# A mixture-of-experts block computed only for the chosen pairs of token and expert

**Profiler page.** One profiled execution on the slowest core, in us unless ns is written; L12 is line 12 of the kernel. 1 busy time (PEld: TensorE's weight loads), 2 busy tenths in 40 slices (PEclk: granted clock), 3 DMA queues, 4 the chain that ended last, 5 costly groups with the idle time before them and its releaser, 6 DMA issues.

```text
span 166.2 us, 3416 instructions
## 1 busy us (share of the span) xinstructions
PE 155.5 (94%) x1336; PEld 125.2 (75%) x1336; DVE 93.4 (56%) x188; ACT 76.9 (46%) x129; POOL 62.9 (38%) x42
## 2 busy tenths in 40 slices
PE   6999999899993899999999999999999999999990
PEld 6443658797561678987997898798699789789980
DVE  2003478428799934872684386188078257338574
ACT  3000175556899008801950880591393096079220
POOL 3000004650086078049107804921940870602242
PEclk9999999999999579999999999999999999999999
DMA  4999200013000800800530071054021000000002
GB/s 159 403 413 423 90 4 4 4 33 161 2 0 10 321 0 6 321 10 0 183 152 0 0 269 66 0 152 179 0 73 69 0 0 0 2 4 0 0 24 71
DMA packets 4621, 14.99 MB, mean 90 GB/s; under 512 B 633, under 2 KB 1537, under 8 KB 4609
## 3 DMA queue, kind: packets, MB, share of 16 engines
q1 hardware_dynamic: 4464, 14.75, 23.9%
q10 hardware_dynamic: 144, 0.06, 0.2%
HBM read 14.42 MB, written 0.39 MB: 89 GB/s over the span
## 4 chain that ended last, share of the span: by engine, by line
PE 91%; ACT 3%; DVE 3%; issue 1%; POOL 0%; ACTq 0%; POOLq 0%
PE banks L925 23%; PE banks L888 22%; PE banks L896 11%; PE banks L932 11%; PE banks L716 4%; PE banks L757 3%; PE banks L792 2%; PE banks L709 2%; PE banks L721 2%; PE banks L777 1%; PE banks L831 1%; PE banks L855 1%; PE banks L881 1%; PE banks L958 1%; ACT q_b L365 1%
## 5 line engine op out<-in xcount | busy, mean ns | idle before, releaser
L413 ACT ACTIVATE h_hi<-banks,cols 128x512 fp32r<-128x512 f32 x48 | 34.3, 715 | 50.8 <-PE banks L896 50.6
L925 PE MATMUL banks<-w_s,h_hi 128*128 128x384 f32 x192 | 56.0, 362 | 0.0
L303 POOL TENSOR_TENSOR w_lo<-raw,w_hi 128x768 fp32r<-128x768 f32 x16 | 31.8, 2006 | 55.1 <-DVE w_hi L445 43.2
L592 DVE TENSOR_TENSOR h_lo<-banks,h_hi 128x512 fp32r<-128x512 f32 x48 | 31.9, 684 | 31.5 <-ACT banks L415 31.5
L932 PE MATMUL banks<-w_s,h_lo 128*128 128x192 f32 x192 | 43.8, 255 | 0.0
L925 PEld LDWEIGHTS banks<-w_s,h_hi 128*128 128x128 f32 x192 | 34.2, 189 | 2.6 <-issue 2.2
L932 PEld LDWEIGHTS banks<-w_s,h_lo 128*128 128x128 f32 x192 | 36.1, 190 | 0.0
L415 ACT ACTIVATE banks<-banks,cols 128x512 f32<-128x512 f32 x48 | 33.2, 691 | 0.0
L309 POOL TENSOR_TENSOR w_s<-raw,w_s 128x1152 fp32r<-128x1152 f32 x8 | 21.3, 2668 | 6.7 <-DVE w_s L449 6.7
L888 PE MATMUL banks<-xa_hi,w_hi 128*128 128x512 f32 x48 | 20.6, 430 | 3.4 <-DVE h_lo L592 3.3
L641 DVE SCALAR_TENSOR_TENSOR acc<-banks,gate,acc 128x384 f32<-128x384 f32 x28 | 17.3, 618 | 8.4 <-PE banks L925 8.0
(11 more groups left out here) (123 smaller groups left out, 159.6 us busy)
## 6 DMA issues: line engine op xcount, KB each, us to landing
raw<-in_w_dram SPq DMA_DIRECT2D x8, 768.0 KB, 5.6
raw<-in_w_dram SPq DMA_DIRECT2D x8, 576.0 KB, 3.7
xw_sb<-in_xw_dram SPq DMA_DIRECT2D x6, 352.0 KB, 4.6
wqk<-in_wqk_dram SPq DMA_DIRECT2D x1, 384.0 KB, 6.2
wv<-in_wv_dram SPq DMA_DIRECT2D x1, 384.0 KB, 6.7
out_dram<-y_out SPq DMA_DIRECT2D x4, 96.0 KB, 1.6
woutd<-in_woutd_dram SPq DMA_DIRECT2D x1, 193.0 KB, 6.2
wout<-in_wout_dram SPq DMA_DIRECT2D x1, 192.0 KB, 8.1
```

The source lines that it names most:

```text
L303: nc.gpsimd.tensor_tensor(w1_lo[slot][:, part], raw1[slot][:, part], w1_hi[slot][:, part].bitcast(F32), ALU.subtract) \
L413: nc.scalar.activation(h_hi[par][:, tile, :], src, ACT.Gelu, bias=bias) \
L592: nc.vector.tensor_tensor(h_lo[par][:, t, :], bank[t], h_hi[par][:, t, :].bitcast(F32), ALU.subtract) \
L925: return pe.matmul(b[:, 0:2 * E], h_hi[par][:, t, tok], w2_s[par][:, t, :, :].rearrange("p a e -> p (a e)"), start=start, stop=stop, skip_ ...
```

**Starting point.**

| what | before |
|---|---|
| time, median of 3 runs | 167.65 us (167.3 to 168.47) |
| time of the profiled execution, its span | 168.02 us, 166.2 us |
| PE busy | 155.5 us (94%) |
| PE weight loads busy | 125.2 us (75%) |
| DVE busy | 93.4 us (56%) |
| ACT busy | 76.9 us (46%) |
| POOL busy | 62.9 us (38%) |
| HBM read | 14.42 MB |

**Reference program.**

```python
xf = x.reshape(-1, Dv)                      # 512 x 192
logits = xf @ Wr + br
gates = jax.nn.softmax(logits, axis=-1)
top_g, top_i = jax.lax.top_k(gates, K)      # K = 2 of E = 8
out = jnp.zeros_like(xf)
for e in range(E):
    w_e = jnp.sum(top_g * (top_i == e), axis=-1)
    h = jax.nn.gelu(xf @ W1[e] + b1[e], approximate=False)   # 192 -> 768
    y = h @ W2[e] + b2[e]                                    # 768 -> 192
    out = out + w_e[:, None] * y
...
h = _layernorm(h + out)
```

**Change tried.** The router's two choices of each token are turned on the chip into row numbers. A triangular product counts, for each expert, how many of the tokens ahead chose it. The first 128 rows of each expert form one tile (eight tiles); the rows beyond go to seven further tiles, whose expert is known only at run time: a register takes its number and the weights are loaded by address. The rows of up to four tiles are gathered by products of the tokens (hi and lo) with 0/1 matrices `pick` made by comparisons. Each tile's two products are plain fp32, with 128 rows and one gelu. All eight experts' weights are loaded ahead into buffers of their own. The fifteen results are written to DRAM (`y_slots`) and each token fetches its two rows with an indirect DMA, multiplies by the gates and adds.

```diff
-WARM_NORM = 6
-WARM_COPY = 3
+WARM_NORM = 14
+WARM_COPY = 4
...
+    EXTRA = (TOP_K * TOKENS - EXPERTS) // P          # 7
+    TILES = EXPERTS + EXTRA                          # 15
+    CHUNK = 4
+    CHUNKS = [range(c, min(c + CHUNK, TILES)) for c in range(0, TILES, CHUNK)]
...
 # sync
+            for e in range(EXPERTS):
+                sp.dma_start(w1_sb[e][:, :], w1[e]).then_inc(w1_in[e], 16)
+                sp.dma_start(w2_sb[e][:, :, :], w2[e]).then_inc(w2_in[e], 16)
...
+            sp.wait_ge(whose_ready, 1)
+            for j in range(TILES):
+                sp.wait_ge(y_tile_ready, j + 1)
+                sp.dma_start(y_slots[P * j:P * (j + 1), :], y_tile[:, j, :]).then_inc(y_stored, 16)
+                if j < EXTRA:
+                    e = sp.value_load(whose_no[0:1, j:j + 1], min_val=0, max_val=EXPERTS - 1)
+                    sp.wait_ge(down_done, j + 1)
+                    sp.dma_start(w1_sb[j][:, :], w1[bass.ds(e, 1)].rearrange("o p f -> (o p) f")) \
+                        .then_inc(w1_in[j], 16)
...
 # gpsimd
+            pool.wait_ge(slots_ready, 1)
+            pool.wait_ge(y_stored, 16 * TILES)
+            for w in range(NT):
+                for n in range(TOP_K):
+                    i = TOP_K * w + n
+                    nc.gpsimd.indirect_dma_start(
+                        y_back[:, i, :], None, y_slots,
+                        bass.IndirectOffsetOnAxis(ap=slot_at[:, i:i + 1], axis=0)) \
+                        .then_inc(y_here[w], 16)
...
 # vector
+            def pick_rows(c):
+                n = len(CHUNKS[c])
+                for w in range(NT):
+                    rows = rank1[:, w, CHUNK * c:CHUNK * c + n] if c < 2 else \
+                        over_row[:, w, CHUNK * (c - 2):CHUNK * (c - 2) + n]
+                    nc.vector.tensor_tensor(
+                        pick[:, w, 0:P * n].rearrange("p (j r) -> p j r", j=n),
+                        cols[:, C_ROW:C_ROW + P].unsqueeze(1).broadcast_to([P, n, P]),
+                        rows.unsqueeze(2).broadcast_to([P, n, P]),
+                        ALU.is_equal).then_inc(pick_ready, 1)
...
+            for j in range(TILES):
+                if j % CHUNK == 1 and j + 3 < TILES:
+                    c = j // CHUNK + 1
+                    copy_tail(c)
+                    if c + 1 < len(CHUNKS):
+                        pick_rows(c + 1)
+                dve.wait_ge(down_done, j + 1)
+                nc.vector.tensor_copy(y_tile[:, j, :], down_part(j)).then_inc(y_tile_ready, 1)
...
 # tensor
+            def gather(c):
+                n = P * len(CHUNKS[c])
...
+                for w in range(NT):
+                    pe.wait_ge(pick_ready, NT * c + w + 1)
+                    for xs in (xs_hi, xs_lo):
+                        for k in range(2):
+                            mm = pe.matmul(bank[4 + k][:, 0:n], xs[:, w, P * k:P * (k + 1)],
+                                           pick[:, w, 0:n], start=(w == 0 and xs is xs_hi),
...
+            def up(j):
...
+                for t in range(HT):
+                    pe.matmul(up_part(j, t), w1_sb[s][:, P * t:P * (t + 1)], xa[:, at],
+                              start=(t < 2), stop=False, skip_group_check=True)
+                for t in range(HT):
+                    rows = slice(EB * (t % 2), EB * (t % 2 + 1))
+                    tail = slice(HID + P * (t // 2), HID + P * (t // 2 + 1))
+                    pe.matmul(up_part(j, t), w1_sb[s][rows, tail], xb[rows, at], start=False,
+                              stop=True, skip_group_check=True).then_inc(up_done, 1)
+
+            def down(j):
...
+                for t in range(HT):
+                    mm = pe.matmul(down_part(j), hidden[j % 2][:, t, :], w2_sb[s][:, t, :],
+                                   start=(t == 0), stop=(t == HT - 1))
+                mm.then_inc(down_done, 1)
...
+            gather(0)
+            pe.wait_ge(x1_act, NT)
+            pe.wait_ge(rt, 1)
+            up(0)
+            pe.wait_ge(slots_ready, 1)
+            for j in range(TILES):
+                if j + 1 < TILES:
+                    up(j + 1)
+                if j % CHUNK == 1 and j + 3 < TILES:
+                    gather(j // CHUNK + 1)
+                down(j)
```

More of the change, by code:

```diff
@@ L93, in build @@
[L93 to L96, removed]
-        gate = sb("gate", [P, NT, EXPERTS])
[L98 to L107, removed]
+        top_no = sb("top_no", [P, NT, TOP_K])
+        zeros = sb("zeros", [P, NT, TOP_K], U32)
+        hot = sb("hot", [P, NT, TOP_K, EXPERTS])
+        chosen = sb("chosen", [P, NT, EXPERTS], F32R)
+        rank1 = sb("rank1", [P, NT, EXPERTS])
@@ new lines, in build @@
+        over = sb("over", [P, NT, EXPERTS])
+        fuller = sb("fuller", [P, EXPERTS, 3])
+        extra = sb("extra", [P, EXPERTS])
+        extra_sum = sb("extra_sum", [P, EXPERTS + 1])
+        at_extra = sb("at_extra", [P, NT, EXPERTS])
+        over_at = sb("over_at", [P, NT, EXPERTS])
+        over_in = sb("over_in", [P, NT, EXTRA, EXPERTS])
+        over_row = sb("over_row", [P, NT, EXTRA])
+        before = sb("before", [1, EXTRA, EXPERTS])
+        whose = sb("whose", [1, EXTRA])
+        whose_no = sb("whose_no", [1, 8], U32)
@@ new lines, in build @@
+        own_at = sb("own_at", [P, NT, EXPERTS])
+        own = sb("own", [P, NT, EXPERTS])
+        slot = sb("slot", [P, NT, EXPERTS])
+        slot_of = sb("slot_of", [P, NT, TOP_K, EXPERTS])
+        slot_no = sb("slot_no", [P, NT, TOP_K])
+        slot_at = sb("slot_at", [P, NT * TOP_K], U32)
+        gates = sb("gates", [P, NT, TOP_K])
+        gate_of = sb("gate_of", [P, NT, TOP_K, EXPERTS])
+        gate = sb("gate", [P, NT, EXPERTS])
+        w1_sb = [sb(f"w1_sb{i}", [P, HID + HID // 2]) for i in range(EXPERTS)]
@@ L109, in stage @@
+        w2_sb = [sb(f"w2_sb{i}", [P, HT, E]) for i in range(EXPERTS)]
+        b1_extra = sb("b1_extra", [P, EXTRA, HT])
+        hidden = [sb(f"hidden{i}", [P, HT, P]) for i in range(2)]
+        y_slots = nc.dram_tensor("y_slots", (TILES * P, E), F32).ap()
         def stage(scope):
@@ L133, in build @@
             attn_b = of("attn_b", [EB + 1, 2, 256])
-        h_hi = [sb(f"h_hi{i}", [P, HT, TOKENS], F32R) for i in range(2)]
-        h_lo = [sb(f"h_lo{i}", [P, HT, TOKENS], F32R) for i in range(2)]
+        pick = sb("pick", [P, NT, CHUNK * P], F32R)
+        xg_a = [sb(f"xg_a{i}", [P, CHUNK * P]) for i in range(2)]
+        xg_b = [sb(f"xg_b{i}", [P, CHUNK * P]) for i in range(2)]
+        y_tile = sb("y_tile", [P, TILES, E])
+        y_back = sb("y_back", [P, NT * TOP_K, E])
+        acc = sb("acc", [P, NT, E])
+        part = sb("part", [P, NT, E])
+        y2 = sb("y2", [P, NT, E])
+        y_out = sb("y_out", [P, NT, E])
         def col(i, at=slice(0, P)):
@@ L145, in build @@
         b2_here = sem("b2_here")
-        raw1_in = [sem(f"raw1_in{i}") for i in range(2)]
-        raw2_in = [sem(f"raw2_in{i}") for i in range(2)]
+        w1_in = [sem(f"w1_in{i}") for i in range(EXPERTS)]
+        w2_in = [sem(f"w2_in{i}") for i in range(EXPERTS)]
+        b1_in = [sem(f"b1_in{i}") for i in range(EXTRA)]
+        y_stored = sem("y_stored")
+        y_here = [sem(f"y_here{i}") for i in range(NT)]
         out_done = sem("out_done")
@@ L227, in build, with up_part, down_part @@
         y2_rstd = sem("y2_rstd")
[L229 to L237, removed]
+        def up_part(j, t):
+            return bank[2 * (j % 2) + t % 2][:, P * (t // 2):P * (t // 2 + 1)]
+        def down_part(j):
+            return bank[6 + j % 2][:, 0:E]
+        counts = bank[7][:, 0:NT * EXPERTS]
+        rank = counts.rearrange("p (w e) -> p w e", e=EXPERTS)
+        total = bank[7][:, NT * EXPERTS:(NT + 1) * EXPERTS]
         def score_bank(r):
@@ L394, in _ @@
                                      bias=col(C_EPS)).then_inc(ln_std, 1)
-            act.wait_ge(nmr_ready, 1)
-            for w in range(2):
+            act.wait_ge(logits_out, 1)
+            for w in range(NT):
+                act.wait_ge(nmr_ready, w // 2 + 1)
                 nc.scalar.activation(x1[:, w, :], bank[w][:, 0:E], ACT.Identity,
@@ L417, in _, with copy_main @@
[L417 to L421, removed]
-                for t in range(HT):
[L423 to L428, removed]
+            def copy_main(c):
+                n = P * len(CHUNKS[c])
+                act.wait_ge(gathered, c + 1)
+                nc.scalar.copy(xg_a[c % 2][:, 0:n], bank[4][:, 0:n]).then_inc(xg_ready, 1)
@@ L430, in _ @@
+            for j in range(TILES):
+                gelu(j)
+                if j % CHUNK == 2 and j + 2 < TILES:
+                    copy_main(j // CHUNK + 1)
             for wp in range(NT):
@@ L596, in _ @@
-            dve.wait_ge(rt_exp, 1)
-            nc.vector.tensor_reduce(lsum[:, :], lexp[:, :, :], AX, ALU.add).then_inc(rt, 1)
-            for wp in range(NT):
-                nc.vector.max(top[:, wp, :], lexp[:, wp, :]).then_inc(rt, 1)
-            rt_count[0] += 1 + NT
-            dve.wait_ge(rt, rt_count[0])
```

(207 more changed lines are left out.)

355 lines of the change are left out of this document (133 added, 222 removed).

**Estimate beforehand.** TensorE was taken to bound the kernel where the change acts. 167.65 - 111 (old products) + 69 (tiles) + 14 (gathers) + 5 (router) + 11 (tail) = 155.65 us, given as 155 us, range 146 to 167.

**Effect.** Faster: a run takes 8.0% less time than it did.

| | before | after |
|---|---|---|
| time, median | 167.56 us (167.3 to 168.47, 4 runs) | 154.69 us (153.69 to 157.06, 4 runs) |
| profiled execution: time, span | 168.02 us, 166.2 us | 155.62 us, 153.8 us |
| PE busy | 155.5 us (94%) | 127.5 us (83%) |
| DVE, ACT, POOL busy | 93.4, 76.9, 62.9 us | 49.9, 46.5, 16.1 us |
| HBM read, written | 14.42 MB, 0.39 MB | 22.00 MB, 1.87 MB |

The ratio is 0.9196 with a 95% interval of 0.912 to 0.9272: the kernel is faster by 8%.

What follows compares the result with a forecast made beforehand.

Steps and rivals of the forecast that it cites:

- What the expert products had cost, 111 us: Four lines of expert products on TensorE: 67% of the chain that ended last, 111 us of 166.2 us, all going away.
- The tiles, 69 us: New expert products on TensorE: about 4.6 us per tile of 128 rows in plain fp32, 69 us for fifteen.
- the gathers, 14 us: Row gathers on TensorE: sixteen fp32r products per chunk at 0.23 us per 512 columns, 14 us for 1920 columns.
- The reloads by address: Weight loads for the extra tiles: have some eight tiles of time and stay off the path.
- Five us more for the router: Ahead of the first expert product: about thirty small VectorE operations and eight larger comparisons, net 5 us over the shorter chain before.
- Eleven us more for the tail: Behind the last product: store 1.6 us, eight indirect fetches at most 13 us, issues overlapping landings, so 11 us added.
- The strongest way to the other side: Tails not side by side (+12 us), fetches 2.5 us each in series (+9 us): 176 us; slower by over 1%, 0.15.

**Why the prediction was right, and which of its steps were not.**

The forecast was 155 us (its sum gave 155.65 us, which was cut off and not rounded), the measured time 154.69 us. The direction and its reason held. That the number fits so closely is in part luck: against the forecast the terms came out 7.4 and 3.6 us lower (the part removed, the tiles) and 7.6 and 3.8 us higher (a slower attention, the tail), and these cancelled. One of them varies by itself: in three profiled kernels with the same early load and the same TensorE instructions up to there, the projection ended at 43.9, 46.0 and 48.0 us.

**The main cause.** The kernel is faster because TensorE, which bounds the expert part, works on fifteen tiles of 128 rows in place of thirty-two (eight experts times four tiles). Each tile became dearer, not cheaper: 4.36 us against 13.60 / 4 = 3.40 us in the repeating part of the kernel before. The expert part still fell from 118.4 to 77.2 us. Two runs bear this out. Plain fp32 alone, with all 512 tokens and without the splits and second gelu, took 179.21 us, slower than before (167.37 us on the same chip). An expert took 15.93 us there, 3.98 us for 128 rows: of the 0.96 us by which a tile became dearer, 0.58 us come with plain fp32, the rest with products of 128 rows in place of 512. And with the seven extra tiles left out, the part from the second tile to the last product lost 37.0 us, where the seven tiles' products and two gathers are 37.4 us.

**What the expert products had cost, 111 us: too small.** The step took the rounded shares of four lines in the chain of waits; unrounded they are 67.9%, 113 us. From first to last product it was 118.4 us: between those lines stood a wait of 3.2 us for ScalarE and VectorE early on (51.55 to 54.77 us), and the bias products, 1.9 us. In the chain of the kernel before, the up-products of three experts read:

```profile
54.77 7.08 PE banks L888 x18
...
86.85 4.20 PE banks L888 x18
...
100.45 4.20 PE banks L888 x18
```

The last two are 13.60 us apart, the price of an expert. The first series stands behind the wait: TensorE was busy for 1.73 us from 50 to 55 us, then ran at a granted clock of 0.50 (the 1.2 GHz level) from 55 to 60 us, and the series took 2.9 us more; that loss lies inside the 113 us. A stretch that is replaced as a whole is to be measured from its first to its last event.

**The tiles, 69 us, and the gathers, 14 us: held.** Fifteen tiles at 4.36 us are 65.4 us; the tails do run side by side (six in 0.87 us). The gathers took 4.0 (the first), 3.9, 3.9 and 3.0 us, 14.8 us together. The reloads by address stayed off the path, as said.

**Five us more for the router: nearly right for what it named.** From the end of the projection to the first up-product the time rose from 5.2 to 11.6 us. The chain of waits goes there through ScalarE's copies and VectorE's counts and comparisons; the first gather, 4.0 us, runs beside them. With these 4.0 us counted among the gathers, 2.4 of the 6.4 us are left for the longer chain. One wait more, 1.34 us until the second tile may start, lies in the expert part. Router and gathers together were put at 19 us and took 6.4 + 1.34 + 10.8 (the other three gathers) = 18.5 us.

**What no step named: embedding and attention became 7.6 us slower.** The change loads 9.4 MB of weights right behind the attention weights, and the forecast, which speaks of the later reloads alone, put this at nothing. With six experts' weights held back until the first gather, the projection ended at 38.0 in place of 46.0 us, and the kernel took 148.32 us. In the kernel after TensorE stops in the attention with nothing to wait for: for 1.56 and 0.56 us while the weights keep the DMA engines full, and for 1.31 us just behind the load. Each stop ends 1.4 to 1.6 us after a block of instructions has been sent, and these blocks are late: the third starts at 35.94 us, against 27.96 us with the load held back. The granted clock, 1.00 (2.4 GHz) from 35 to 40 us, then fell to a mean of 0.66 from 40 to 45 us, behind the stop of 1.31 us, which says that it spent most of that time on the 1.2 GHz level, and the projection's first four products took 2.92 us in place of 1.55. The Trainium skill, "Runtime: NRT & Kernel Launch", section "Instruction fetch mechanics", says that each engine's instructions are refilled in blocks of 16 KiB over a DMA queue, and that the cost of crossing a block is mostly hidden. With the load held back the trace agrees (no stop of more than 0.65 us in the attention); under the full load and just behind it, it does not.

**Eleven us more for the tail: too small, 14.8 us.** The step let issues overlap landings and took 1.6 us, a plain store, as the upper bound of a fetch. The landings do overlap; the issues themselves are serial. In the kernel after, the chain of the tail reads (start us, us, what):

```profile
134.83 0.37 DVE y_tile L732
135.21 1.59 DMA y_slots<-y_tile
...
137.65 1.17 POOL y_back L365
138.81 0.30 issue
139.12 0.95 POOL y_back L365
...
144.14 2.68 DMA y_back<-y_slots,slot_at
...
146.91 0.81 DVE part L751
```

Eight issues of 0.95 us (the first 1.17) with 0.30 us between take 10 us, from 137.65 to 147.59 us. Rows land 2.5 to 2.9 us after their issue starts, and only when both rows of its tokens are there come a tile's additions, norm and store. With one fetch for each token instead of two, the tail fell from 19.0 to 14.8 us. The Trainium skill, "DMA: Bandwidth & Descriptors", section "Anatomy of one DMA — SWDGE (gpsimd) path", gives a DMA issued by GpSimd 2.0 us fixed plus its bytes over 436 GB/s. For a fetch of 128 rows of 768 bytes that would be an estimate of 2.2 us; the trace has 2.6 us at the median from issue to landing.

**The sum, term by term.** Forecast: -111 + 69 + 14 + 5 + 11 = -12 us. Measured on the spans: -118.4 + 77.2 + 4.0 (first gather) + 2.4 (router) + 7.6 (slower attention) + 14.8 (tail) = -12.4 us. The part removed was 7.4 us larger than said, and the part that no step saw was 7.6 us.

The strongest way to the other side, tails in series and fetches of 2.5 us, did not occur: six tails took 0.87 us, and a fetch cost 1.25 us.

**What to carry to other kernels.**

Computing less work can pay even when each unit of it becomes dearer: here 15 tiles at 4.36 us beat 32 at 3.40 us. (Whether split products on the gathered rows would be cheaper still, no run here tests.) Price the replaced stretch from event to event, and look for the gain's givebacks at both ends: rows that go through DRAM and come back one fetch after another made the tail 19.0 us here, in place of 4.2 us. And a weight load that is early enough is not free because it is early: in this kernel its place is where TensorE issues few, long products; moved there, the same load cost nothing and the kernel became 5.5 us faster.

**What the hardware showed that was not expected.**

- The long load slowed TensorE in attention, where products are short and many (64 records in 1.06 us), and not in the expert part, where a tile's 36 records take 4.36 us: there the same load, at a DMA share of 0.60 over the part, left the 77.2 us unchanged. The blocks of instructions show the difference: with the load held back they start 3.6 to 4.3 us apart in attention (20.45, 24.33, 27.96, 32.30 us) and 14 to 17 us apart in the expert part (58.07, 75.07, 88.84 us), so that there is more time for a late one.
- A stop of 1.31 us at 37.57 us came after the load had ended; the run with the load held back has none at that place. The delay was carried on by the blocks: the one ahead of this stop started at 35.94 us, as the load ran out, and ended at 37.28 us.
